# Hot groups ahead, cold rows gathered in pairs, layer 1 over column groups, and loads tied to steps

**Profiler page.** How to read it: one execution, slowest core, us unless ns; L and a number is a source line. 1 busy time by engine, 2 the same in 40 slices (tenths; PEclk the granted TensorE clock), 3 DMA queues, 4 the chain that set the end, 5 groups by cost and what they waited for, 6 DMA issues and landing times.

```text
span 127.8 us, 2981 instructions; the slowest of 8 cores (123.4 to 127.8 us)
## 1 busy us (share of the span) xinstructions
PE 106.6 (83%) x1292; PEld 59.9 (47%) x1292; DVE 93.9 (74%) x125; ACT 18.4 (14%) x37; POOL 40.7 (32%) x47
## 2 busy tenths in 40 slices
PE   0179950958998889998879798799899999999993
PEld 0164330327647234654435444454455454456870
DVE  1139999379399999799878959999989788770200
ACT  0281061101003000100000100142010030011232
POOL 1787358750565654446544350000000000000000
PEclk9999999599999967999999999999999999999999
DMA  5599999999940100100000010000000000000000
GB/s 39 164 239 256 264 278 290 335 309 309 320 121 10 15 10 5 15 10 8 12 10 10 10 15 0 0 0 5 0 0 5 0 5 0 5 0 0 0 0 0
DMA packets 7489, 9.83 MB, mean 77 GB/s; under 512 B 2105, under 2 KB 6050, under 8 KB 7350
## 3 DMA queue, kind: packets, MB, share of 16 engines
q1 hardware_dynamic: 5408, 8.36, 23.3%
q0 software_dynamic: 1280, 0.66, 3.4%
q10 hardware_dynamic: 790, 0.63, 2.2%
HBM read 9.65 MB, written 0.00 MB: 76 GB/s over the span
## 4 chain that ended last, share of the span: by engine, by line
PE 64%; DVE 14%; another core or an unknown queue 9%; issue 6%; DMA 3%; ACT 1%; SPq 0%; DVEq 0%
PE Y L380 20%; PE Z L398 15%; PE L L357 12%; DVE one L552 10%; PE L L421 7%; DVE prod L584 4%; PE Z L357 4%; DMA idh<-ids_hot 3%; PE Y L421 3%; PE Y L432 2%; PE Y L440 1%; ACT h L511 0%; SPq L288 0%; ACT z L490 0%
## 5 line engine op out<-in xcount | busy, mean ns | idle before, releaser
L584 DVE TENSOR_TENSOR prod<-Y,xcols 128x1024 f32<-128x1024 f32 x42 | 49.5, 1219 | 8.6 <-PE Y L380 8.6
L329 POOL DMA_INDIRECT rows<-cold_rows,idx x40 | 40.0, 1001 | 32.2 <-DMA rows<-cold_rows,idx 20.9
L380 PE MATMUL Y<-xcols,mats 32*128 32x256 f32 (+1 forms) x440 | 31.9, 414 | 9.1 <-DVE xcols L558 4.4
L552 DVE TENSOR_SCALAR one<-idb,count 125x1024 f32<-125x1024 f16 (+2 forms) x54 | 31.9, 660 | 2.3 <-issue 2.3
L398 PE MATMUL Z<-prod,sel 128*32 128x256 f32 x400 | 28.6, 395 | 0.9 <-ACT z L490 0.5
L380 PEld LDWEIGHTS Y<-xcols,mats 32*128 32x128 f32 (+1 forms) x440 | 18.6, 179 | 21.3 <-issue 21.0
L357 PE MATMUL L<-one,tab 125*32 125x256 f32 x292 | 22.1, 427 | 1.3 <-DMA tab<-tbl 1.0
L398 PEld LDWEIGHTS Z<-prod,sel 128*32 128x32 f32 x400 | 11.0, 111 | 14.8 <-issue 5.3
L357 PEld LDWEIGHTS L<-one,tab 125*32 125x32 f32 x292 | 12.2, 122 | 10.0 <-issue 4.8
L421 PE MATMUL L<-z,w_sb 128*128 128x256 f32 x40 | 12.7, 415 | 0.0
L490 ACT ACTIVATE z<-Z 128x256 f32<-128x256 f32 (+1 forms) x7 | 2.7, 384 | 52.6 <-PE Z L398 41.2
(11 more groups left out here) (26 smaller groups left out, 26.7 us busy)
## 6 DMA issues: line engine op xcount, KB each, us to landing
w_sb<-w SPq DMA_DIRECT2D x1, 1792.0 KB
tab<-tbl SPq DMA_DIRECT2D x9, 140.0 KB
mats<-m_wide SPq DMA_DIRECT2D x1, 1216.0 KB
mats<-m_wide SPq DMA_DIRECT2D x1, 896.0 KB
tab<-tbl SPq DMA_DIRECT2D x7, 112.0 KB
rows<-cold_rows,idx POOLq DMA_INDIRECT x40
mats<-m_wide SPq DMA_DIRECT2D x1, 576.0 KB
w_sb<-w SPq DMA_DIRECT2D x1, 512.0 KB
```

The source lines that it names most:

```text
L329: pool.indirect_dma_start(out=rows[:, c, k, :], out_offset=None, in_=cold_rows, in_offset=bass.IndirectOffsetOnAxis(ap=idx[:, n:n + 1], ax ...
L380: last = pe.matmul(Y[c:c + width, 2 * ((2 * s + pair) % RING) + bank, half * BLK:(half + 1) * BLK], mats[D * r:D * (r + 1), u * P + c:u * ...
L552: last = dve.tensor_scalar(one[:, home(i, t), q0:q1, :], idb[:, i, q0:q1, :], count[:, pers.index(per), t:t + 1], None, ALU.is_equal)
L584: dve.tensor_tensor(prod[:, half, :, :].rearrange("p b (u c) -> p b u c", c=BLK), Y[:, pair:pair + 2, :].rearrange("p b (u c) -> p b u c", ...
```

**Timings so far.**

| what | value |
|---|---|
| time, three runs | 129.22 us median (128.24 to 130.35) |
| the profiled execution | 129.93 us, its slowest core's span 127.8 us |
| PE busy | 106.6 us (83%) |
| DVE busy | 93.9 us (74%) |
| POOL busy | 40.7 us (32%) |
| ACT busy | 18.4 us (14%) |
| chain that ended last | PE 64%, DVE 14% |
| granted clock of the cores | 0.946 to 0.986 |

**Computes.**

```python
e = jnp.stack([tbl_0[ids[:, 0]], ..., tbl_39[ids[:, 39]]], axis=1)        # (2048, 40, 32)
iidx, jidx = jnp.triu_indices(40, k=1)
z = jnp.einsum('bpd,pde,bpe->bp', e[:, iidx, :], bilinear_matrices, e[:, jidx, :])   # (2048, 780)
h = jnp.concatenate([z, dense_ctx], axis=1)
h = jnp.maximum(h @ W_top1 + b_top1, 0.0)      # 796 -> 512
h = jnp.maximum(h @ W_top2 + b_top2, 0.0)      # 512 -> 256
y = h @ W_top3                                 # 256 -> 1
```

**Change tried.** Wave 2 and wave 3 move ahead of cold group 1 in ORDER, so steps 2 to 5 need hot groups alone, and the slots follow. Wave 1 is looked up before step 0; the other lookups come behind the multiplies of a step, and their columns are saved behind the mixed columns. VectorE turns cold group 0 straight behind the one-hots of wave 1. The gathers of cold groups 1 to 4 are issued in pairs, each pair once the one before has landed. The matrices and tables of later steps are loaded behind the multiplies of steps 0 and 1, and w1, w2, the small arrays and the last matrices behind those of step 3. Each 128x128 matmul of layer 1 becomes four of 128x32 on the four column groups. The first layer-1 matmuls go from steps 7, 8, 10, 11 to 9, 10, 11, 12.

```diff
--- before.py
+++ after.py
@@ -44,7 +44,7 @@
 COLD = [tuple(COLD_FIELDS[c:c + GF]) for c in range(0, len(COLD_FIELDS), GF)]
 
 
-ORDER = [("hot", 0), ("cold", 0), ("hot", 1), ("cold", 1), ("hot", 2), ("hot", 3), ("cold", 2), ("hot", 4), ("cold", 3), ("cold", 4)]
+ORDER = [("hot", 0), ("cold", 0), ("hot", 1), ("hot", 2), ("hot", 3), ("cold", 1), ("hot", 4), ("cold", 2), ("cold", 3), ("cold", 4)]
 FIELDS_OF = [HOT[i] if kind == "hot" else COLD[i] for kind, i in ORDER]
 GROUP_OF = {what: g for g, what in enumerate(ORDER)}
 
@@ -129,7 +129,7 @@
 
 
 
-LAYER_AT = {7: [(0, 0)], 8: [(1, 0)], 10: [(0, 1)], 11: [(1, 1)], 14: [(0, 2)], 15: [(1, 2)],
+LAYER_AT = {9: [(0, 0)], 10: [(1, 0)], 11: [(0, 1)], 12: [(1, 1)], 14: [(0, 2)], 15: [(1, 2)],
             17: [(2, 0)], 18: [(3, 0)], 19: [(2, 1), (3, 1)], 20: [(2, 2)], 21: [(3, 2)], 22: [(2, 3)], 23: [(3, 3)],
             24: [(2, 4), (3, 4)]}
 LATE = [(j, k) for k in range(FIRST_K, ZT - 2) for j in range(ASIDE)]
@@ -143,14 +143,13 @@
 
 
 
-HOTS_AT = {1: (2, 5, 10), 2: (3, 0, 5), 3: (3, 5, 10), 4: (4, 0, 5), 5: (4, 5, 10)}
-LOOKS_AT = {1: [(1, 0, 8), (2, 0, 5)], 2: [(2, 5, 10)], 3: [(3, 0, 5)], 4: [(3, 5, 10)], 5: [(4, 0, 5)], 6: [(4, 5, 10)]}
+HOTS_AT = {1: (2, 2, 10), 2: (3, 0, 5), 3: (3, 5, 10), 5: (4, 0, 5), 6: (4, 5, 10)}
+LOOKS_AT = {0: (2, 0, 5), 1: (2, 5, 10), 2: (3, 0, 5), 3: (3, 5, 10), 5: (4, 0, 5), 6: (4, 5, 10)}
 TURN_AT = {c: need(GROUP_OF["cold", c]) for c in range(len(COLD))}
 
-BURST = {2: 4, 3: 2, 4: 2}
-FIRST_BURSTS = {0: 13, 4: 18}
+BURST = 2
 HOMES = 18
-SOON = 5
+SOON = 2
 WAVE_PAIR = (0, 2, 1, 0, 2)
 STAGED_BY = {2: 1, 3: 3, 4: 4}
 
@@ -291,17 +290,25 @@
             for k in range(2):
                 u0, u1 = LOADS[k]
                 sp.dma_start(mats[:, u0 * P:u1 * P], m_wide[:, u0 * P:u1 * P]).then_inc(s_m[k], DMA)
-            load_tables(sp, 2)
-            for k in range(2, len(LOADS)):
-                if k in (3, 4):
-                    load_tables(sp, k)
+            def load_matrices(k):
                 u0, u1 = LOADS[k]
                 sp.dma_start(mats[:, u0 * P:u1 * P], m_wide[:, u0 * P:u1 * P]).then_inc(s_m[k], DMA)
+
+            load_tables(sp, 2)
+            load_tables(sp, 3)
+            load_matrices(2)
+            sp.wait_ge(s_y, 1)
+            load_matrices(3)
+            load_tables(sp, 4)
+            sp.wait_ge(s_y, 2)
+            load_matrices(4)
+            sp.wait_ge(s_y, 4)
             sp.dma_start(w1_sb[:, :, :], w1.rearrange("(t p) n -> p t n", p=P)).then_inc(s_w, DMA)
             sp.dma_start(w2_sb[:, :, :], w2.rearrange("(t p) n -> p t n", p=P)).then_inc(s_w, DMA)
             sp.dma_start(w3_sb[:, :], w3).then_inc(s_w, DMA)
             sp.dma_start(b1_sb[:, :], b1).then_inc(s_w, DMA)
             sp.dma_start(b2_sb[:, :], b2).then_inc(s_w, DMA)
+            load_matrices(5)
 
             sp.wait_ge(s_used, len(HOT))
             sp.dma_start(z[P - DENSE:P, ZT - 1, :], dense).then_inc(s_dense, DMA)
@@ -321,9 +328,7 @@
             for c in range(len(COLD)):
                 for k in range(KB):
                     n = c * KB + k
-                    if c == 1 and k in FIRST_BURSTS:
-                        pool.wait_ge(s_hot, FIRST_BURSTS[k])
-                    if c > 1 and k % BURST[c] == 0:
+                    if c > 0 and k % BURST == 0:
                         b = c if k > 0 else c - 1
                         pool.wait_ge(s_rows[b], (k if k > 0 else KB) * DMA)
                     pool.indirect_dma_start(
@@ -418,8 +423,11 @@
                     pe.wait_ge(s_dense, DMA)
 
                 start = j in (0, ASIDE) if k == 0 else j < ASIDE and k == FIRST_K
-                last = pe.matmul(stage(j) if first_sums else layer_bank(j), w1_sb[:, k, j * P:(j + 1) * P], z[:, k, :],
-                                 start=start, stop=k == ZT - 1 or first_sums and k == FIRST_K - 1, skip_group_check=True)
+                to = stage(j) if first_sums else layer_bank(j)
+                for q in range(GF):
+                    last = pe.matmul(to[D * q:D * (q + 1), :], w1_sb[:, k, j * P + D * q:j * P + D * (q + 1)], z[:, k, :],
+                                     start=start, stop=k == ZT - 1 or first_sums and k == FIRST_K - 1,
+                                     skip_group_check=True)
                 if (j, k) == (ASIDE - 1, FIRST_K - 1):
                     last.then_inc(s_first, 1)
                 if k == ZT - 1:
@@ -448,10 +456,11 @@
             look_up(0, 0, PLACES[0])
             for i in range(3, len(HOT)):
                 spread_ids(i)
+            look_up(1, 0, PLACES[1])
             for s in range(NS):
-                for i, t0, t1 in LOOKS_AT.get(s, ()):
-                    look_up(i, t0, t1)
                 multiply(s)
+                if s in LOOKS_AT:
+                    look_up(*LOOKS_AT[s])
                 if s >= LAG:
                     add_up(s - LAG)
                 for j, k in LAYER_AT.get(s, ()):
@@ -523,13 +532,15 @@
             save_columns(0)
             spread_saved(3)
             spread_saved(4)
+            save_columns(1)
             for s in range(NS):
-                for i, _, t1 in LOOKS_AT.get(s, ()):
-                    if t1 == PLACES[i]:
-                        save_columns(i)
                 for k in MIXED:
                     if k // PAIR == s:
                         mix(k)
+                if s in LOOKS_AT:
+                    i, _, t1 = LOOKS_AT[s]
+                    if t1 == PLACES[i]:
+                        save_columns(i)
                 if s >= TILE + LAG - 1 and (s - LAG) % TILE == TILE - 1:
                     save_z((s - LAG) // TILE)
                 if s == PUT_ASIDE_AT:
@@ -602,9 +613,8 @@
             dve.wait_ge(s_count, len(pers))
             one_hots(0, 0, PLACES[0])
             one_hots(1, 0, PLACES[1])
-            one_hots(2, 0, 3)
             turn(0)
-            one_hots(2, 3, SOON)
+            one_hots(2, 0, SOON)
             for s in range(NS):
 
                 if s in HOTS_AT:
```

**Effect.** Run time went up by 2.4%.

The kernel became slower: 132.44 us median (131.3 to 133.87), against 129.3 us before, the median with a fourth run beside the three above. The ratio is 1.0245, with a 95% interval of 1.0181 to 1.0308: slower, and by about 2%. Ratios leave out executions in which one die ran longer at a lower granted clock; where all executions of a kernel were of that kind, only its time is given. The profiled execution after took 131.3 us, the fastest of four, so what the traces explain is some 1.4 us of the 3.1.

A forecast was written before the change was run, and what follows sets the result against it. The prediction took VectorE's queue of one-hots and products, and its holes, to bound the kernel up to about 60 us. From 129.2 us it took 6 for the early part and 1.5 for layer 1: 121.7 us, range 118.5 to 126.5.

The forecast's parts named there:

- The gathers: Cold groups 1 to 4: the likely sum added no time for gathering in pairs; possible delay only leaned the range upward.
- strongest rival: Cold gathers: sixteen waiting pairs land the last group near 98 us, some 10 us late; kernel 131 us; chance 0.04.
- Later loads cost nothing if each lands before its step.: Loads moved behind later steps: they add 0 us as long as each lands before its step.
- The early part: VectorE's queue up to about 60 us: first multiplies near 20 us, step 7 at 57.8 instead of 64.58; 6 us gained.
- Layer 1: Layer-1 matmuls in column groups: narrow loads hide better, saving 0.1 to 0.15 us on some fourteen visits, 1.5 us.

The follow-up runs named there:

- the two after them: Changed kernel, cold group 1 gathered in pairs: with groups 2 to 4 in fours, 137.65 us; with group 2 in fours, 3 and 4 in pairs, 131.24 us.

**Why the prediction was wrong.**

The prediction said 121.7 us (118.5 to 126.5), 0.87 for faster. The kernel took 132.44 us against 129.3, 2.45% slower. The main cause is that the rows of the last cold group land too late: the gathers now go in sixteen pairs that each wait for the one before, the last pair lands at 98.0 us, and VectorE, free at 93.15, stands 4.9 us (3.6 to 6.2 on seven of the eight cores). With the rows of that one group not gathered, and all else as changed, the kernel took 125.26 us, 7.2 less.

- **The gathers, the step that failed.** The sum that gave 121.7 us had no term for the pairs: it put their waiting at nothing. The prediction named them as its strongest rival, with the last rows near 98 us and 131 us in all, and gave it 0.04. What was wrong is the choice of the likeliest case. Sixteen quiet pairs of 3.9 us from 17.84, where the first was issued, would have ended near 80, well ahead of the 93.15 at which VectorE came free; but the changed kernel itself puts 3.5 MB of loads behind step 3, into the middle of the pairs. Two of them then took 7.7 and 6.1 us to land instead of 2.4, and earlier ones, under other loads, up to 5.2. A rival that follows from the rows by addition deserved about even odds. That its 131 came so near is partly luck: it reckoned with a wait of some 10 us and no loss of clock, and the wait was 4.9 us with 1.9 us of low clock behind it.
- **"Later loads cost nothing if each lands before its step."** This failed as well. Each load did land in time, but it slowed something else: with the loads put back to the start and the pairs kept, the kernel took 127.69 us, 4.7 less. The Trainium skill, page "DMA: Bandwidth & Descriptors", section "Latency and other measured facts", gives 0.2 us for an access to the main memory on average and 2 us at high load. This trace agrees in direction: a pair landed in 2.4 us with the queues quiet and in up to 7.7 us under the loads.
- **The early part, 6 us.** The mechanism, one-hots out of the way of the first products, held. On cores 4 to 7 the first multiplies started at 19.5 to 20.4 us and step 7 at 57.0 to 58.4, as forecast (20 and 57.8). On core 0, the slowest, they started at 21.48 us and step 7 at 59.97, 4.6 us ahead of the 64.58 before, and VectorE reached the turn of the last group 3.9 us earlier. The step that was mis-sized is TensorE's, which the sum left out of the start: on core 0 the last lookups of wave 0 came in pieces, with holes between 13.7 and 15.7 us though their one-hots were done at 13.07, so those of wave 1 began at 17.89 us instead of 16.26 as on core 4. What made those holes is not shown.
- **Layer 1, 1.5 us.** This held, if anything sized too small. A visit takes 0.43 instead of 0.63 us, and putting the 128x128 matmuls back, with the old pacing of the gathers in both, cost 1.9 us (138.95 against 137.06) and 2.2 us in the median of the undisturbed die.
- **The clock, not in the prediction.** While VectorE waited, TensorE ran dry from 95.2 to 99.7 us, and the granted clock fell to its lower level, 1.2 GHz (0.50 from 99.7 to 103.7 us). The next sixteen multiplies took 2.09 instead of 1.15 us and the sums behind them 1.94 instead of 1.07. From the last turn to the end core 0 took 31.1 us, and 29.2 with the last group not gathered, so the wait cost 1.9 us more than itself. The Trainium skill, page "TensorE: Matmul & The Clock Gate", section "What's actually happening", says that the array's clock is gated by how busy it has been, with 1.2 GHz as the idle state; the trace agrees, as the clock stood at 0.50 right behind those 4.5 idle us.
- **What the prediction took for pacing only.** It saw the pairs as a pure delay. With the old pacing put back in the changed kernel (group 1 without waits, group 2 in fours), one die ran at 117 to 118 us and the other at 127 to 134, so the whole took 137.06 us. With pairs for the first cold group and fours for the rest it was 137.65 us, and 125.68 us, on another chip, once groups 3 and 4 were not gathered. Pairs bring the dies within some 4 us of each other, and make the last rows late. The gain of the change shows in the undisturbed die, a median of 117.3 us against 123.6 for the same die in the kernel before, but none of the runs that gather everything has it on both dies.

It stays open why one die loses instruction time. The profile names no releaser for those holes, and no run told the cores' sharing of a die from a limit inside each core. Gathers in flight have a part in it, since the loss ends when they end and shrinks when they are left out, but they do not explain its size: the kernel before paces its gathers the same way and its dies lie 2 us apart, while the changed order with the old pacing and the old loads has them 11 us apart (118.0 and 129.2 us). Which die suffers seems to go with the chip. The runs with the old pacing were on one chip and held up cores 4 to 7, the two after them on another and held up cores 0 to 3, and in the kernel before the same die of each was behind, by 2 us (125.8 against 123.6, and 125.6 against 123.6).

**What to carry to other kernels.**

When a stream of transfers is throttled to a fixed number in flight, multiply: trips times round trip, with the round trip taken under the load that will be there, against the time at which the last item is wanted. Moving bulk loads out of one engine's way moves them into the way of whatever runs later, so look at what else is in flight at their new place. Before loosening such a throttle, look at every core, since the slowest sets the time and may be held up by the very transfers that help the others.

**What the runs showed of the hardware.**

- With four or more indirect gathers in flight on each core, one die of the chip took 9 to 18 us more in the changed order, while the other ran undisturbed. In the kernel before, with groups 1 and 2 gathered in the same way, the same die took only 2 us more. From 60 to 85 us, with groups 2 to 4 in fours, the DMA share was 0.08 on both dies, at 12 GB/s, so it is not bandwidth of the DMA engines.
- The holes fall on engines that have no part in the gathers: TensorE issued four or five matmuls about every 1.5 us in place of 24 in 1.33 us, and VectorE stood 15.95 us.
- 128x32 weight loads on four column groups hide behind the matmuls ahead of them: 0.43 us for a visit of layer 1, where one with 128x128 loads took 0.63.
